# Turning the normalised input with a VectorE block transpose and 16 SBUF-to-SBUF transfers in place of TensorE transposes

**Trace summary.** The page is one execution under the profiler, slowest core; times in us unless marked ns, Lnnn a source line. Parts: engine busy times, 40 slices in busy tenths (PEclk is TensorE's granted clock), DMA queues, the critical chain, the costliest instruction groups (busy, mean ns, idle before and its releaser), DMA issues.

```text
span 835.3 us, 13538 instructions
## 1 busy us (share of the span) xinstructions
PE 809.6 (97%) x3794; PEld 665.7 (80%) x3794; DVE 647.6 (78%) x1196; ACT 506.7 (61%) x843; POOL 222.8 (27%) x753
## 2 busy tenths in 40 slices
PE   2889999999999999999999999999999999999997
PEld 2778888888888888888888888888888888888875
DVE  4768887778887777888777888777788877788764
ACT  3666665566666566666556666656666655666663
POOL 4342213333222333221333322233322133332100
PEclk9999999999999999999999999999999999999999
DMA  8000111110111110111111011111011111101001
GB/s 265 5 0 1 52 51 50 52 34 18 51 51 50 50 50 7 43 50 50 50 50 34 17 50 50 50 50 50 10 40 50 50 50 50 36 15 51 26 25 51
DMA packets 37946, 37.36 MB, mean 45 GB/s; under 512 B 2704, under 2 KB 37280, under 8 KB 37920
## 3 DMA queue, kind: packets, MB, share of 16 engines
q1 hardware_dynamic: 36000, 36.51, 13.5%
q10 hardware_dynamic: 1920, 0.54, 0.3%
HBM read 20.27 MB, written 16.78 MB: 44 GB/s over the span
## 4 chain that ended last, share of the span: by engine, by line
PE 94%; issue 2%; POOL 2%; DVE 1%; ACT 1%; DMA 0%; DVEq 0%; ACTq 0%; POOLq 0%
PE bank L828 27%; PE bank L821 27%; PE bank L761 21%; PE bank L822 7%; PE bank L774 4%; PE bank L842 3%; PE bank L803 1%; PE bank L804 1%; PE bank L794 1%; PE bank L793 1%; PE bank L892 0%; DVE xn L573 0%; POOL newton L361 0%; POOL newton L360 0%; PE bank L857 0%
## 5 line engine op out<-in xcount | busy, mean ns | idle before, releaser
L445 ACT ACTIVATE r_buf<-bank,s 128x512 f32<-128x512 f32 x256 | 176.5, 689 | 284.6 <-PE bank L822 283.0
L616 DVE CAST q_h<-q_buf 128x512 fp32r<-128x512 f32 x256 | 110.3, 431 | 152.0 <-ACT q_buf L451 150.3
L618 DVE TENSOR_TENSOR q_l<-q_buf,q_h 128x512 fp32r<-128x512 f32 x256 | 205.5, 803 | 8.8
L828 PE MATMUL bank<-q_h,tern 128*128 128x512 f32 x512 | 205.2, 401 | 0.8 <-DVE q_l L618 0.8
L821 PE MATMUL bank<-xT_h,tern 128*128 128x512 f32 x512 | 199.6, 390 | 0.3 <-ACT low_st L500 0.3
L828 PE MATMUL bank<-q_l,tern 128*128 128x512 f32 x512 | 199.8, 390 | 0.0
L821 PE MATMUL bank<-xT_l,tern 128*128 128x512 f32 x512 | 199.4, 389 | 0.0
L374 POOL TENSOR_TENSOR fg_l<-fg,fg_h 128x512 fp32r<-128x512 f32 x32 | 48.6, 1520 | 489.5 <-ACT fg_h L425 489.5
L451 ACT ACTIVATE q_buf<-r_buf 128x512 f32<-128x512 f32 x256 | 161.6, 631 | 10.9
L821 PEld LDWEIGHTS bank<-xT_h,tern 128*128 128x128 f32 x512 | 96.1, 188 | 21.3 <-ACT low_st L500 0.8
L821 PEld LDWEIGHTS bank<-xT_l,tern 128*128 128x128 f32 x512 | 96.1, 188 | 20.3
(11 more groups left out here) (138 smaller groups left out, 1144.1 us busy)
## 6 DMA issues: line engine op xcount, KB each, us to landing
xbuf<-L_attn_x SPq DMA_DIRECT2D x32, 512.0 KB, 4.3
out<-obuf SPq DMA_DIRECT2D x31, 512.0 KB, 3.0
wfc_nat<-L_ffn_w_fc SPq DMA_DIRECT2D x1, 1024.0 KB, 12.4
wpj_nat<-L_ffn_w_proj SPq DMA_DIRECT2D x1, 1024.0 KB, 9.5
wu_nat<-L_attn_W_U SPq DMA_DIRECT2D x1, 512.0 KB, 9.1
out<-obuf SPq DMA_DIRECT2D x2, 256.0 KB, 2.1
wv_all<-L_attn_W_V ACTq DMA_DIRECT2D x1, 256.0 KB, 5.6
wtop_nat<-L_attn_W_toP ACTq DMA_DIRECT2D x1, 128.0 KB, 6.9
```

Source lines behind the costliest of these rows:

```text
L445: act.activation(r_buf[:, h % 2, :], p_bank[h % 2][:, :], ACT.Relu, scale=s1[:, h:h + 1]).then_inc(r_done, 1)
L616: dve.tensor_copy(q_h[:, h % QR, :], q_buf[:, h % QR, :]).then_inc(qh_done, 1)
L618: dve.tensor_tensor(q_l[:, h % QR, :], q_buf[:, h % QR, :], q_h[:, h % QR, :], ALU.subtract).then_inc(ql_done, 1)
L828: ins = pe.matmul(y_bank[g][:, :], tern2[:, h, g * P:(g + 1) * P], m[:, h % QR, :], start=False, stop=(h == H - 1 and m is q_l))
```

**Timings so far.**

| | before |
|---|---|
| median time | 838.36 us (837.58 to 838.65) |
| span of the profiled execution | 835.3 us |
| TensorE (PE) busy | 809.6 us, 97% |
| VectorE (DVE) busy | 647.6 us, 78% |
| ScalarE (ACT) busy | 506.7 us, 61% |
| GpSimd (POOL) busy | 222.8 us, 27% |
| granted TensorE clock, in tenths of full speed | 9 in all 40 slices |
| chain of waits, share by engine | PE 94%, issue 2%, POOL 2%, DVE 1%, ACT 1% |
| queue of the loads and stores, share of 16 DMA engines | 13.5% |

**Computes.**

```python
xn = _layernorm(x)                                   # x: (16, 1024, 256)
# recurrence
pre = einsum('btd,dp->btp', xn, W_toP);  U = einsum('btd,dpa->btpa', xn, W_U)
Fg  = sigmoid(einsum('btd,dp->btp', xn, W_F))
t   = (U * W_V).sum(-1) + pre
lam = sigmoid(einsum('btp,pr->btr', Fg, W_lam));  u_in = einsum('btp,pr->btr', t, B_mat)
s   = scan(s * lam + u_in)                           # along the 1024 tokens
h1  = einsum('btp,pd->btd', t + einsum('btr,rp->btp', s, C_mat), W_fromP)
# two layers, weights rounded to -1, 0, 1 with a scale per row
r   = maximum(bitlinear(xn, w_fc) + gate * (xn @ v.T @ fast_b.T @ u.T), 0)
h2  = bitlinear(r * r, w_proj)
out = x + h1 + h2
```

**Modification.** The tokens of a tile are laid out anew: four neighbouring tokens lie on one partition (`(n p c) d`), where before a partition held every 128th token. For all tiles but the first, TensorE no longer transposes the normalised input. VectorE transposes it in blocks of 32 x 32 into `x_blk`, and SyncE moves the blocks with 16 SBUF-to-SBUF transfers of 32 partitions each into `xT`; ScalarE and VectorE then form `xT_h` and `xT_l` from `xT` in SBUF and not from PSUM. On VectorE the statistics move from h = 2 to h = 0, the normalisation from h = 7 to h = 3, and the block transpose stands at h = 4; on GpSimd the moments go ahead of `fg_low`. SyncE issues the 16 transfers of tile i+2 after the store of tile i-1 and the load of tile i+3. The scaled output `yT` is written in an order that undoes the new layout.

```diff
--- before.py
+++ after.py
@@ -40,6 +40,7 @@
 UNROLL = 4
 LAG = 2
 QR = 4
+BLK = 32
 EPS = 1e-5
 NEWTON = 3
 POOL_STEPS = 4 + 4 * NEWTON - 1
@@ -69,8 +70,8 @@
     H = HID // P
     assert (KD, H, CH, TPS) == (2, 8, 4, 2) and PR == 64 and 4 * R == P - PR and NT % UNROLL == 0
 
-    x_t = x.rearrange("b t d -> (b t) d").rearrange("(n c p) d -> n p c d", c=CH, p=P)
-    out_t = out.rearrange("b t d -> (b t) d").rearrange("(n c p) d -> n p c d", c=CH, p=P)
+    x_t = x.rearrange("b t d -> (b t) d").rearrange("(n p c) d -> n p c d", c=CH, p=P)
+    out_t = out.rearrange("b t d -> (b t) d").rearrange("(n p c) d -> n p c d", c=CH, p=P)
 
     with ExitStack() as ctx:
         def sb(name, shape, dt=F32):
@@ -146,6 +147,8 @@
         rstd = sb("rstd", [P, CH])
         newton = sb("newton", [P, CH])
         xn = sb("xn", [P, CH, D])
+        x_blk = sb("x_blk", [P, D // BLK, P])
+        xT = sb("xT", [P, KD, TOK])
         xT_h = sb("xT_h", [P, 2, KD, TOK], F32R)
         xT_l = sb("xT_l", [P, 2, KD, TOK], F32R)
         fg = sb("fg", [P, TOK])
@@ -207,6 +210,8 @@
         pool_steps = sem("pool_steps")
         rstd_done = sem("rstd_done")
         xn_done = sem("xn_done")
+        blocks_done = sem("blocks_done")
+        x_turned = sem("x_turned")
         xT_ready = sem("xT_ready")
         xTh_done = sem("xTh_done")
         xTl_done = sem("xTl_done")
@@ -260,6 +265,12 @@
             who = readers[step]
             eng.wait_ge(prep_act if who == "act" else prep_vec, readers[:step + 1].count(who))
 
+        X_TURNS = 16 * (P // BLK) ** 2
+
+        def in_order(chunked, *at_):
+
+            return chunked[(slice(None), *at_, slice(None))].rearrange("p (c q) -> p q c", c=CH)
+
         block = ctx.enter_context(nc.Block())
 
         def run_tiles(eng, tile_steps):
@@ -293,18 +304,35 @@
             for n in range(1, UNROLL):
                 sp.dma_start(xbuf[:, n, :, :], x_t[n]).then_inc(x_loaded[n], 16)
 
+            groups = P // BLK
+            blk = x_blk[:, :, :].rearrange("p (k j) t -> p k j t", j=groups)
+
+            def turn_groups(i):
+
+                sp.wait_ge(blocks_done, at(i, 1, 0))
+                for a in range(groups):
+                    for j in range(groups):
+                        sp.dma_start(xT[j * BLK:(j + 1) * BLK, :, a * P:(a + 1) * P],
+                                     blk[a * BLK:(a + 1) * BLK, :, j, :]).then_inc(x_turned, 16)
+
+            turn_groups(1)
+
             def tile_steps(i, k):
                 if is_tile(i, 0):
+                    turn_groups(2)
                     return
 
                 sp.wait_ge(added, at(i, 2, 0))
                 sp.dma_start(out_t[bass.ds(i - 1, 1)].rearrange("n p c d -> p (n c) d"),
                              obuf[:, (k - 1) % 2, :, :]).then_inc(stored[(k - 1) % 2], 16)
                 if isinstance(i, int) and i + 3 >= NT:
+                    if i + 2 < NT:
+                        turn_groups(i + 2)
                     return
                 sp.dma_start(xbuf[:, (k + 3) % UNROLL, :, :],
                              x_t[bass.ds(i + 3, 1)].rearrange("n p c d -> p (n c) d")
                              ).then_inc(x_loaded[(k + 3) % UNROLL], 16)
+                turn_groups(i + 2)
 
             run_tiles(sp, tile_steps)
             for j in range(2):
@@ -384,10 +412,10 @@
             moments_of(1)
 
             def tile_steps(i, k):
+                if not (isinstance(i, int) and i + 2 >= NT):
+                    moments_of(i + 2)
                 if not is_tile(i, NT - 1):
                     fg_low(i + 1)
-                if not (isinstance(i, int) and i + 2 >= NT):
-                    moments_of(i + 2)
 
             run_tiles(pool, tile_steps)
 
@@ -413,9 +441,15 @@
 
             def xT_high(i, k):
                 for half in range(KD):
-                    act.wait_ge(xT_ready, at(i, KD, half + 1))
-                    act.wait_ge(p_ready, at(i, H, -H))
-                    act.activation(xT_h[:, k % 2, half, :], m_bank[half][:, :], ACT.Copy).then_inc(xTh_done, 1)
+                    if is_tile(i, 0):
+                        act.wait_ge(xT_ready, half + 1)
+                        turned = in_order(m_bank[half])
+                    else:
+                        act.wait_ge(x_turned, at(i, X_TURNS, 0))
+                        act.wait_ge(p_ready, at(i, H, -H))
+                        turned = xT[:, half, :].rearrange("p (q c) -> p q c", c=CH)
+                    act.activation(xT_h[:, k % 2, half, :].rearrange("p (q c) -> p q c", c=CH), turned, ACT.Copy
+                                   ).then_inc(xTh_done, 1)
 
             def gates(i):
                 act.wait_ge(f_ready, at(i, 1, 1))
@@ -453,7 +487,8 @@
             def y_scaled(i):
                 act.wait_ge(q_used, at(i, H, H))
                 act.wait_ge(oT_ready, at(i, 2, 0))
-                act.activation(yT[:, 0, :], y_bank[0][:, :], ACT.Copy, scale=s2[:, 0:1]).then_inc(y0_done, 1)
+                act.activation(in_order(yT, 0), y_bank[0][:, :].rearrange("p (q c) -> p q c", c=CH), ACT.Copy,
+                               scale=s2[:, 0:1]).then_inc(y0_done, 1)
 
 
             act.wait_ge(ident_ready, 3)
@@ -568,15 +603,28 @@
 
             def norm(i, k, chunks):
                 dve.wait_ge(rstd_done, at(i, 1, 1))
-                dve.wait_ge(xT_ready, at(i, KD, 0))
+                if is_tile(i, 1):
+                    dve.wait_ge(xT_ready, KD)
                 for c in chunks:
                     dve.tensor_scalar(xn[:, c, :], xbuf[:, k % UNROLL, c, :], mean[:, c:c + 1],
                                       rstd[:, c:c + 1], ALU.subtract, ALU.mult).then_inc(xn_done, 1)
 
+            def turn_blocks(i):
+
+                dve.wait_ge(xn_done, at(i, CH, CH))
+                dve.wait_ge(x_turned, at(i, X_TURNS, -X_TURNS))
+                dve.transpose(x_blk[:, :, :].rearrange("p j (t c) -> p c j t", c=CH),
+                              xn[:, :, :].rearrange("p c (j f) -> p c j f", f=BLK)).then_inc(blocks_done, 1)
+
             def xT_low(i, k):
                 for half in range(KD):
                     dve.wait_ge(xTh_done, at(i, KD, half + 1))
-                    dve.tensor_tensor(xT_l[:, k % 2, half, :], m_bank[half][:, :], xT_h[:, k % 2, half, :],
+                    if is_tile(i, 0):
+                        turned = in_order(m_bank[half])
+                    else:
+                        turned = xT[:, half, :].rearrange("p (q c) -> p q c", c=CH)
+                    dve.tensor_tensor(xT_l[:, k % 2, half, :].rearrange("p (q c) -> p q c", c=CH), turned,
+                                      xT_h[:, k % 2, half, :].rearrange("p (q c) -> p q c", c=CH),
                                       ALU.subtract).then_inc(xTl_done, 1)
 
             def z_low(i, k):
@@ -630,7 +678,8 @@
             def y_scaled(i):
                 dve.wait_ge(q_used, at(i, H, H))
                 dve.wait_ge(oT_ready, at(i, 2, 0))
-                dve.tensor_scalar(yT[:, 1, :], y_bank[1][:, :], s2[:, 1:2], None, ALU.mult).then_inc(y1_done, 1)
+                dve.tensor_scalar(in_order(yT, 1), y_bank[1][:, :].rearrange("p (q c) -> p q c", c=CH), s2[:, 1:2],
+                                  None, ALU.mult).then_inc(y1_done, 1)
 
 
             moments(0, 0)
@@ -710,6 +759,8 @@
             guess(1)
             signs(sign2, wpj_nat, s2_half, range(KD), below2_done, sign2_ready)
             scan(0, 0)
+            norm(1, 1, range(CH))
+            turn_blocks(1)
 
             def tile_steps(i, k):
                 last = is_tile(i, NT - 1)
@@ -717,11 +768,13 @@
                 for h in range(H):
                     if h == 0 and is_tile(i, 0):
                         split_q(0, 0)
-                        norm(1, 1, range(CH))
                         t_low(0)
+                        moments(2, 2)
                         continue
                     if h == 0:
                         t_low(i)
+                        if two_more:
+                            moments(i + 2, k + 2)
                     if h == 1 and is_tile(i, 0):
                         dve.wait_ge(wfrom_h_done, 1)
                         dve.tensor_tensor(wfrom_l[:, :], prep_bank(WF_STEP)[:, 0:D], wfrom_h[:, :],
@@ -730,10 +783,12 @@
                         xT_low(i + 1, k + 1)
                     if h == 2 and not is_tile(i, 0):
                         y_scaled(i - 1)
-                    if h == 2 and two_more:
-                        moments(i + 2, k + 2)
+                    if h == 1 and two_more:
+                        guess(i + 2)
+                    if h == 3 and two_more:
+                        norm(i + 2, k + 2, range(CH))
                     if h == 4 and two_more:
-                        guess(i + 2)
+                        turn_blocks(i + 2)
                     if h == 4 and not last:
                         z_low(i + 1, k + 1)
                     if h == 5 and not last:
@@ -742,8 +797,6 @@
                         add_residual(i - 1, k - 1)
```

(17 more changed lines are left out.)

**Estimate beforehand.** TensorE, busy 97% of the span, was taken as the bound. A wait of some 2.1 us less 0.79 saved gave about 1.4 us lost a tile, about 45 us over 31 tiles: 883 us, range 812 to 965.

**After the run.** The kernel now needs 22.3% more time.

The changed kernel takes 1024.41 us (1023.65 to 1025.23) against 838.41 us: 1.223 times as long, 95% interval 1.221 to 1.226.

The account below looks back on a forecast made before the run.

Parts of the forecast that it names:

- TensorE as the bound, 0.79 us saved a tile: TensorE, busy 97%, loses eight input transposes in 31 of 32 tiles; alone this would save about 25 us.
- Slower, because the last transfer lands behind ScalarE's turn: Last transfer near 417.2, while ScalarE starts its rounding copy at 415.07 today; chance of slower 0.77.
- Sixteen issues at 0.45 us, 7.2 us in all: SyncE's transfers behind store and load: issues begin after 407.69, 0.45 us each with gap, and last until 414.9.
- the last landing: After SyncE's issues: a 32 KB transfer taken to land in 1.9 us, near 416.8, later near 417.2.
- the splitting into high and low parts: From ScalarE's rounding copy to VectorE's low part: 2.56 us, putting the new end near 419.8.
- the gate product: TensorE's product that needs the turned input: now at 418.45, due 0.79 us earlier, at 417.66.
- TensorE waits 2.1 us and gains 0.79, a net 1.4 us: TensorE per tile: a wait of some 2.1 us against 0.79 saved, a net loss of about 1.4 us.
- 31 tiles: The net loss of about 1.4 us a tile counted over 31 tiles, about 45 us.
- A block transpose of 1.2 us, for which VectorE has room: VectorE, 78% busy: 1024 elements a partition estimated at 1.2 us, from 0.41 us for a normalisation of 256.
- If the issues back up: SyncE's transfer issues could each take 0.7 us, making the loss several times larger; no separate chance given.

Follow-up runs that it names:

- the versions with a shortened queue: Changed kernel with GpSimd issuing 8 of 16 transfers (883.84 us), or all ahead of the store and ScalarE issuing the load (881.01 us); later variants down to 863.34 us.

**Why the prediction was wrong: the direction held, the size did not.**

**The main cause.** SyncE issues the 16 transfers of a tile one by one, behind the store and the load, and needs 10.3 us for it (0.60 us each and a gap of 0.04). The turned input therefore lands after TensorE needs it: TensorE waits 4.35 us a tile, then runs twelve products at the lower of its two clock levels. That it is the issuing and not the moving was shown by two kernels that move the same bytes: with half of the bytes in 16 transfers the kernel took 1023.9 us, with 8 whole transfers 872.4. Nor did other transfers under way lengthen an issue: with GpSimd issuing half of them at the same time, one of SyncE's still took 0.60 us.

**TensorE as the bound, 0.79 us saved a tile.** Right: the transposes left its queue. What was saved did not show, since TensorE now waited.

**Slower, because the last transfer lands behind ScalarE's turn.** Right in mechanism: the waits lead from the gate product over `xT_l` and `xT_h` to the transfers (152.9 us of ScalarE's time).

**Sixteen issues at 0.45 us, 7.2 us in all.** This step failed first. The estimate was scaled from a load and a store of 0.39 us; these transfers take 0.64 with the gap, 10.26 us in all, 3.1 more. Why a small transfer takes SyncE longer than a load of 512 KB is not shown. Other terms were too large: the last landing came 1.3 us after the end of the last issue (1.9 forecast, from a row that counts from the start of an issue), and the splitting into high and low parts took 1.95 us (2.56 forecast). With the gate product due 0.3 us sooner after the store than reckoned, that leaves a wait of 4.35 us where 2.1 was forecast. On moving issues to another engine the Trainium skill, page "DMA: Bandwidth & Descriptors", section "Rules for kernel authors", says that spreading transfers over several issuing engines gains no bandwidth and saves issue time alone. The run with half of the issues on GpSimd agrees as to the issue time (883.8 us); no run here measures the bandwidth.

**TensorE waits 2.1 us and gains 0.79, a net 1.4 us.** This sum took for granted that the products behind a wait run as fast as before. After the idle 4.35 us the granted clock is 0.50 for 5.3 us, and twelve products cost 2.57 us more; 4.35 + 2.57 - 0.79 = 6.1 us a tile. With 18 products of no use put into the gap the mean clock of the run was 0.994, not 0.898, and the kernel took 980.8 us, so some 43 us of the loss hang on the clock.

**31 tiles.** The loss was counted over equal tiles, with nothing for the start. The mean time from one store to the next rose from 24.56 to 30.35 us (30 times: 173.8 us), and the first store came 14.2 us later; together 188.0, the difference of the profiled spans being 188.1.

**A block transpose of 1.2 us, for which VectorE has room.** It took 2.06 us, because the new layout makes it write single words 16 bytes apart; written in runs of 32 words it took 1.24. The 1.2 did not follow from the row given for it (four normalisations of 0.41 us are 1.64), so that it fits the second form is luck. Beside transposes on TensorE VectorE does have room: all of the new work, unread, cost 13.6 us (850.1), the new order alone nothing (837.3), the new layout alone 3 (839.6).

**What is left once the transfers are in time.** The kernel stayed at 863 to 884 us in the versions with a shortened queue, 25 to 50 above the kernel before as measured beside each. This second, smaller loss has three parts. The first is the start: with half of the transfers on GpSimd the first store came 7 to 11 us later than in the kernel before, and transposing the second tile on TensorE too regained 8.5. The second is VectorE's order: with 21 to 22 us of work a tile VectorE kept TensorE waiting at one place after another, 0.4 to 1.3 us a tile. The third is TensorE itself: wherever GpSimd issued transfers, products started 0.233 us apart and not 0.228 to 0.229, at a granted clock of 1.00. An estimate from these figures and some 100 products a tile is 0.5 us a tile, some 15 in all, where the transposes were to save 0.79 us a tile. It showed in every kernel with issues on GpSimd and in no other; why is open.

**"If the issues back up", the case named for the top of the range.** It was nearest to what came, but its 0.7 us an issue was not carried through the sum, which by itself would have gone beyond 965 us, to some 1000.

**Only the place in the queue?** With all 16 transfers issued ahead of the store the kernel still took 1020.6 us, because the load then stood behind them and the next statistics waited for it. With that load issued by ScalarE besides, it took 881.0. So neither place in SyncE's queue is free: ahead of the store the 10.2 us of issues make the load late, behind it the turned input. How much of the last 25 us a wholly new order for VectorE would bring, with all issues on SyncE, was not tried.

**What to carry to other kernels.**

Count the issues, not the bytes: a step cut into 16 small transfers costs 16 times the issue of one, in order, on the engine that issues them, and whatever stands behind them in that queue waits too. Before work is taken off the bounding engine, work out when the replacement is ready against when it is needed, and add to a long wait of TensorE the products that follow it at the lower clock: here 2.57 us after 4.3 us of idling, while in versions with waits of 1.2 us the granted clock of a whole tile stayed at 1.00. When a bounding engine gets faster by 3%, the next in-order engine, here VectorE with 21 to 22 us of work in a tile of 25, can hold it up at one place after another. And compare the time of one instruction of the bounding engine between versions: 2% more on each product took back more than half of a gain of 3%.

**What the runs showed of the hardware.**

- An issue on SyncE took 0.35 to 0.39 us for a 512 KB load or store (medians, before and after the change), 0.60 us for a 32 KB transfer from SBUF to SBUF over 32 partitions, and as much with 16 KB; on GpSimd the same 32 KB issue took 0.53 us.
- VectorE's transpose of 1024 words a partition took 1.24 us written in runs of 32 words and 2.06 us written 16 bytes apart. The Trainium skill, page "SBUF — State Buffer", section "Door 1: The DMA port swizzle", speaks of lines of 16 bytes and a penalty for each access that goes to a new line; these two numbers agree with that, since each word 16 bytes on is in a new line.
- VectorE's scaling into `yT` took 1.12 us with writes 512 bytes apart and 0.75 us in one run, ScalarE's 1.18 and 0.67.
- After 4.0 to 4.2 us of idling, by the brackets of TensorE's timeline, the granted clock was 0.50 to 0.51 for 5.3 us, in every tile between 170 and 900 us.
- TensorE's products of 512 columns started 0.233 us apart in the six kernels in which GpSimd issued transfers, through the whole tile and not only beside the issues, and 0.228 to 0.229 in those in which it issued none, both at a granted clock of 1.00.
